# Causal attention in a fused Flamingo block: the mask applied by VectorE and GpSimd instead of mask products on TensorE, and a sign flag read from lower halves

## The edit

- The 512 mask matmuls are gone, in the maxima and in the scores. VectorE reduces a diagonal piece with a `tensor_tensor_reduce` (add a mask from SBUF, take the maximum) and writes the masked scores to SBUF beside it; other pieces keep `tensor_reduce`.
- Masked probabilities are set to zero by GpSimd: an `affine_select` over the first 128 columns of both heads of each diagonal piece, eight for a pair, after ScalarE's exponential and before the products with values.
- GpSimd no longer splits the signs. They are stored to the scratch as loaded, and ScalarE sums the absolute values of their lower 16 bits. Where the flag is set, the last phase reloads and rounds them; SyncE's program now branches on the flag as well.
- GpSimd's other work moves: weight splits of pair n stand between the fourth and fifth select of an iteration; the split of the attention output's weights goes in eight parts over iterations 1 to 8 instead of two in iteration 5; one rounding goes to ScalarE.
- TensorE's order at the start of an iteration: three maxima come ahead of the first scores, and the last group of products of the pair before comes behind the first group of scores instead of ahead of it. Scores of one head wait for that head's maxima only.

```diff
@@ GpSimd
-                def probe(n, e):
-                    eng.wait_ge(sign_in[e].sem, sign_in[e].at(n))
-                    past(eng, sign_out[e], n - 1)
-                    eng.tensor_tensor(SIGN_H[e][:], SIGN[e][:], ONE[:].unsqueeze(2).to_broadcast([P, HF, P]), ALU.mult).then_inc(probed.sem, probed.unit)
-                    eng.wait_ge(probed.sem, probed.at(n, 2 * e + 1))
-                    past(eng, judged, n - 1, e + 1)
-                    eng.tensor_tensor(SIGN_L[e][:], SIGN[e][:], SIGN_H[e][:].bitcast(F32), ALU.subtract).then_inc(probed.sem, probed.unit)
...
+                def keep(v, p):
+                    eng.wait_ge(ex.sem, ex.at(v, 2 * p + 2))
+                    part = PT[p % NPT][:, :, 0:P]
+                    eng.affine_select(part, part, [[0, 2], [1, P]], ALU.is_ge, 0.0, base=0, channel_multiplier=-1).then_inc(kept.sem, kept.unit)
+
+                def between(n):
+                    for e in range(2):
+                        cut_weights(n, e)
+                    if n in WALL_SPLIT_AT:
+                        cut_wall(WALL_SPLIT_AT.index(n))
+                    if n in EXPAND_SPLIT_AT:
+                        cut_expand(EXPAND_SPLIT_AT.index(n))
...
+                for n in range(PAIRS + 1):
+                    for p in DIAG:
+                        if front(n - 1):
+                            keep(n - 1, p)
+                        if front(n) and p == TT - 1:
+                            between(n)
@@ TensorE, maxima
-                    diag = k0 + w == (q + 1) * P
-                    mm = eng.matmul(ps[:, bank, 0:w], ST[0][n % 3][0:STACK, e, q * P:(q + 1) * P], ST[1][n % 3][0:STACK, e, k0:k0 + w],
-                                    start=True, stop=not diag, skip_group_check=True)
-                    if diag:
-                        mm = eng.matmul(ps[:, bank, w - P:w], t["ident_r"][:], t["masks_r"][:, 1], start=False, stop=True,
-                                        skip_group_check=True)
-                    mm.then_inc(mx.sem, mx.unit)
+                    eng.matmul(ps[:, bank, 0:w], ST[0][n % 3][0:STACK, e, q * P:(q + 1) * P], ST[1][n % 3][0:STACK, e, k0:k0 + w],
+                               start=True, stop=True, skip_group_check=True).then_inc(mx.sem, mx.unit)
@@ TensorE, scores (the same two matmuls become one), products and order
-                    if p == 0 and e == 0:
-                        eng.wait_ge(row_dve.sem, row_dve.at(v, 2))
-                        eng.wait_ge(row_act.sem, row_act.at(v, 2))
+                    if p == 0:
+                        eng.wait_ge(row_dve.sem, row_dve.at(v, e + 1))
+                        eng.wait_ge(row_act.sem, row_act.at(v, e + 1))
...
+                    if p in DIAG:
+                        eng.wait_ge(kept.sem, kept.at(v, DIAG.index(p) + 1))
...
-                    if front(n - 2):
-                        weigh_group(n - 2, LAST_GROUP)
...
+                        if g == 0 and front(n - 2):
+                            weigh_group(n - 2, LAST_GROUP)
                         if g and front(n - 1):
                             weigh_group(n - 1, g - 1)
@@ ScalarE
                 def judge(n, e):
-                    eng.wait_ge(probed.sem, probed.at(n, 2 * e + 2))
+                    eng.wait_ge(sign_in[e].sem, sign_in[e].at(n))
                     past(eng, judged, n, e)
-                    eng.activation(SIZE[:], SIGN_L[e][:].rearrange("p f o -> p (f o)").bitcast(F32), ACT.Abs,
+                    eng.activation(SIZE[:], SIGN[e][:].rearrange("p f o -> p (f o)").bitcast(I16)[:, 0::2], ACT.Abs,
                                    accum_out=APART[:, n * 2 + e:n * 2 + e + 1]).then_inc(judged.sem, judged.unit)
@@ VectorE
-                    eng.tensor_reduce(MAXES[:, e, q, k0 // T:k0 // T + 1], ps[:, ring_bank(n, ("max", m)), 0:w], AX.X, ALU.max).then_inc(mx_read.sem, mx_read.unit)
+                    top, scores = MAXES[:, e, q, k0 // T:k0 // T + 1], ps[:, ring_bank(n, ("max", m)), 0:w]
+                    if k0 + w == (q + 1) * P:
+                        past(eng, mx_read, n, m - 2)
+                        eng.tensor_tensor_reduce(MASKED[m % 3][:, 0:w], scores, WIDE_MASK[:, T - w:T], 1.0, -3e38, ALU.add, ALU.max, top
+                                                 ).then_inc(mx_read.sem, mx_read.unit)
+                    else:
+                        eng.tensor_reduce(top, scores, AX.X, ALU.max).then_inc(mx_read.sem, mx_read.unit)
@@ SyncE, transfers
-                def load_weights(e, n):
+                def load_sign(e, n):
+                    past(eng, judged, n - 1, e + 1)
+                    past(eng, sign_out[e], n - 1)
                     eng.dma_start(SIGN[e][:], io["sign"][n:n + 1, :, e * HF:(e + 1) * HF].rearrange("a p f o -> (a p) f o")
                                   ).then_inc(sign_in[e].sem, sign_in[e].unit)
...
                 def store_weights(e, n):
-                    eng.wait_ge(probed.sem, probed.at(n, 2 * e + 2))
-                    eng.dma_start(io["sign_h"][n:n + 1, :, e * HF:(e + 1) * HF].rearrange("a p f o -> (a p) f o"), SIGN_H[e][:].bitcast(F32)
+                    eng.wait_ge(sign_in[e].sem, sign_in[e].at(n))
+                    eng.dma_start(io["sign_s"][n:n + 1, :, e * HF:(e + 1) * HF].rearrange("a p f o -> (a p) f o"), SIGN[e][:]
                                   ).then_inc(sign_out[e].sem, sign_out[e].unit)
```

More of the change, by code:

```diff
@@ L8 @@
 I32 = mybir.dt.int32
+I16 = mybir.dt.int16
 ALU = mybir.AluOpType
@@ L113, in setup_phase @@
         loads = [(pos_i[:], io["pos"]), (inv[:], io["inv_freq"]), (gates[:], io["gates"]),
-                 (idf[:], io["ident"]), (masks[:], io["masks"]),
+                 (idf[:], io["ident"]), (t["mask"][:], io["mask"]),
                  (t["read1_gb"][:], io["read1_gb"])]
@@ L200, in _ @@
                 eng.wait_ge(act_order.sem, act_order.next(0))
-                eng.activation(t["ident_r"][:], idf[:], ACT.Copy)
-                eng.activation(t["masks_r"][:], masks[:], ACT.Copy).then_inc(act_order.sem, 1)
+                eng.activation(t["ident_r"][:], idf[:], ACT.Copy).then_inc(act_order.sem, 1)
                 eng.wait_ge(act_order.sem, act_order.next(0))
@@ L849, in attention_phase @@
         SIGN = [sb(f"sign_raw{a}", [P, HF, P]) for a in range(2)]
-        SIGN_H, SIGN_L = ([sb(f"sign_{k}{a}", [P, HF, P], F32R) for a in range(2)] for k in ("high", "low"))
-        SIZE = sb("sign_low_size", [P, HF * P])
+        WIDE_MASK, MASKED = sb("wide_mask", [P, T]), [sb(f"masked_scores{a}", [P, T]) for a in range(3)]
+        sb("apart_of_sign", [P, 4 * HF * P - 4 * T])
+        SIZE = sb("sign_tail_size", [P, HF * P])
         WRAW = [sb(f"weight_raw{a}", [P, WIDE[a]]) for a in range(2)]
@@ L894, in attention_phase @@
         ready, ones_in = ev("ready", per=3), ev("ones")
+        DIAG = [p for p, x in enumerate(SCP) if x[2] == x[1] * P]
+        kept = ev("diagonal_probs_kept", per=len(DIAG))
         sign_in = [ev(f"sign_in{a}", unit=16) for a in range(2)]
@@ L899, in attention_phase @@
         wall_in, wall_out = ev("wall_in", unit=16), ev("wall_out", unit=16)
-        probed, judged = ev("probed", per=4), ev("judged", per=2)
-        weight_cut, wall_expand_y_cut = ev("weight_cut", per=4), ev("wall_expand_y_cut", per=6)
+        judged = ev("judged", per=2)
+        weight_cut, wall_expand_y_cut = ev("weight_cut", per=4), ev("wall_expand_y_cut", per=2 * HC + 5)
         const_y_in = ev("const_y_in", unit=16)
@@ L912, in attention_phase @@
         ROW_AT, JUDGE_AT = {5: 0, 10: 1}, (5, 8)
-        WALL_SPLIT_AT, EXPAND_SPLIT_AT = 5, 8
+        WALL_SPLIT_AT, EXPAND_SPLIT_AT = tuple(range(1, 1 + 2 * HC)), (10, 11, 12)
         RING, m = [], 0
@@ L970, in load_operands, with load_weights @@
                         eng.dma_start(dst, src).then_inc(loaded[n % 2].sem, loaded[n % 2].unit)
-                def load_weights(e, n):
+                def load_sign(e, n):
+                    past(eng, judged, n - 1, e + 1)
+                    past(eng, sign_out[e], n - 1)
                     eng.dma_start(SIGN[e][:], io["sign"][n:n + 1, :, e * HF:(e + 1) * HF].rearrange("a p f o -> (a p) f o")
                                   ).then_inc(sign_in[e].sem, sign_in[e].unit)
+                def load_weights(e, n):
                     eng.dma_start(WRAW[e][:], io[("mlp_up", "mlp_proj")[e]][n:n + 1].rearrange("a p n -> (a p) n")
@@ L993, in _ @@
                     load_weights(e, 0)
+                    load_sign(e, 0)
                 for a in range(UNITS):
@@ L1006, in _ @@
                         store_heads(n - 2)
-                    if n == PAIRS - 4:
+                    if n == PAIRS - 3:
                         for a in range(2):
                             eng.wait_ge(stored[a].sem, stored[a].at(PAIRS // 4 - 1))
-                        eng.wait_ge(wall_expand_y_cut.sem, wall_expand_y_cut.at(k=4))
+                        eng.wait_ge(wall_expand_y_cut.sem, wall_expand_y_cut.at(k=2 * HC + 3))
```

(101 more changed lines are left out.)

1 line of the change is left out of this document (removed).

## The program it belongs to

```python
def attention(qkv_in, qkv_w, pos):            # b = 2, l = 1024, NH = 16 heads, HD = 32
    ...
    scores = jnp.einsum('bqhd,bkhd->bhqk', q, k) / np.sqrt(HD).astype(np.float32)
    mask = jnp.tril(jnp.ones((l, l), dtype=bool))
    scores = jnp.where(mask, scores, jnp.float32(-1e+30))
    p = jax.nn.softmax(scores, axis=-1)
    o = jnp.einsum('bhqk,bkhd->bqhd', p, v)
    return o.reshape(b, l, H)
...
# signs: 2048 x 2048, every element +1.0 or -1.0
sign = jnp.where(w >= 0, 1.0, -1.0).astype(jnp.float32)
```

## The kernel as it stood

| | |
|---|---|
| time, median of 3 runs | 2141.85 us (2139.91 to 2142.38) |
| profiled execution, span | 2139.6 us |
| TensorE matmul busy | 1926.9 us, 90% |
| VectorE busy | 1314.8 us, 61% |
| ScalarE busy | 891.5 us, 42% |
| GpSimd busy | 478.7 us, 22% |
| moved by DMA | 464.72 MB, mean 217 GB/s |

### Its profile

One profiled execution on the slowest core, in us unless ns is written; L12 is line 12 of the kernel. 1 busy time (PEld: TensorE's weight loads), 2 busy tenths in 40 slices (PEclk: granted clock), 3 DMA queues, 4 the chain that ended last, 5 costly groups with the idle time before them and its releaser, 6 DMA issues.

```text
span 2139.6 us, 25304 instructions
## 1 busy us (share of the span) xinstructions
PE 1926.9 (90%) x9818; PEld 1357.8 (63%) x9818; DVE 1314.8 (61%) x1403; ACT 891.5 (42%) x1191; POOL 478.7 (22%) x362
## 2 busy tenths in 40 slices
PE   4789888999999962799899999999999999989997
PEld 0344446666666642577677776777776777666776
DVE  5476767666466559577567468467478467577100
ACT  4646654577577660351361530261430261432000
POOL 0013442778667800000000011100011100011110
PEclk8889998799899986899999999999999999999999
DMA  7547357999999723456558558667568667658676
GB/s 263 163 111 219 118 156 170 307 315 292 324 272 317 244 83 144 172 212 257 206 210 318 190 172 254 208 250 293 189 174 248 212 246 278 239 163 231 159 174 134
DMA packets 156283, 464.72 MB, mean 217 GB/s; under 512 B 34176, under 2 KB 34816, under 8 KB 138752
## 3 DMA queue, kind: packets, MB, share of 16 engines
q1 hardware_dynamic: 123568, 324.16, 47.8%
q0 software_dynamic: 30432, 128.46, 19.4%
q10 hardware_dynamic: 2160, 10.43, 1.4%
HBM read 323.79 MB, written 139.20 MB: 216 GB/s over the span
## 4 chain that ended last, share of the span: by engine, by line
PE 42%; DMA 7%; DVE 7%; ACT 4%; issue 2%; SPq 0%; POOLq 0%; POOL 0%; DVEq 0%; ACTq 0%
PE ps L1946 15%; PE ps L1756 8%; PE ps L1758 7%; PE ps L1757 7%; DMA sign_h<-sign_h_scratch 5%; DMA up<-up_s_scratch 2%; PE ps L1815 1%; PE ps L1824 1%; ACT L1975 1%; DVE Y L2272 1%; PE ps L1865 1%; PE ps L1853 1%; PE ps L1776 1%; DVE hidden L2221 0%; DVE hidden L2218 0%
## 5 line engine op out<-in xcount | busy, mean ns | idle before, releaser
L1946 PE MATMUL ps<-XH,sign_h 128*128 128x512 f32 x768 | 309.2, 403 | 18.3 <-DMA sign_h<-sign_h_scratch 13.3
L1946 PE MATMUL ps<-XL,sign_h 128*128 128x512 f32 x768 | 302.3, 394 | 0.0
L1296 DVE TENSOR_REDUCE maxes<-ps 128x1 f32<-128x512 f32 (+3 forms) x384 | 191.3, 551 | 108.7 <-PE ps L1088 69.8
L1200 ACT ACTIVATE probs<-ps 128x512 f32<-128x512 f32 (+3 forms) x384 | 178.4, 490 | 116.7 <-PE ps L1115 91.0
L1756 PE MATMUL ps<-ZH,up 128*128 128x512 f32 x512 | 204.5, 399 | 15.6 <-DVE ZL L2301 8.9
L1758 PE MATMUL ps<-ZH,up 128*128 128x512 f32 x512 | 200.5, 392 | 0.0
L1757 PE MATMUL ps<-ZL,up 128*128 128x512 f32 x512 | 200.4, 391 | 0.0
L1946 PEld LDWEIGHTS ps<-XH,sign_h 128*128 128x128 f32 x768 | 146.0, 190 | 66.7 <-DMA sign_h<-sign_h_scratch 17.5
L1946 PEld LDWEIGHTS ps<-XL,sign_h 128*128 128x128 f32 x768 | 146.1, 190 | 31.6 <-issue 1.9
L1669 POOL DMA_DIRECT2D out<-product_scaled x64 | 55.9, 873 | 446.1 <-DVE product_scaled L2370 446.1
L1130 PE MATMUL ps<-probs,values 128*32 128x512 f32 (+3 forms) x768 | 136.2, 496 | 0.0
(11 more groups left out here) (366 smaller groups left out, 4203.5 us busy)
## 6 DMA issues: line engine op xcount, KB each, us to landing
sign_h<-sign_h_scratch SPq DMA_DIRECT2D x256, 256.0 KB, 4.2
up<-up_s_scratch SPq DMA_DIRECT2D x58, 1024.0 KB, 6.2
proj<-proj_s_scratch SPq DMA_DIRECT2D x58, 640.0 KB, 3.9
X<-in_x_read POOLq DMA_DIRECT2D x16, 1024.0 KB, 9.0
xn_scratch<-X SPq DMA_DIRECT2D x16, 1024.0 KB, 14.6
sign_raw<-in_sign SPq DMA_DIRECT2D x32, 512.0 KB, 8.5
sign_h_scratch<-sign_high SPq DMA_DIRECT2D x32, 512.0 KB, 7.3
up_s_scratch<-weight_split SPq DMA_DIRECT2D x16, 1024.0 KB, 5.8
```

The source lines that it names most:

```text
L1200: eng.activation(PT[p % NPT][:, e, 0:w], ps[:, score_bank(v, p, e), 0:w], ACT.Exp, scale=HD ** -0.5).then_inc(ex.sem, ex.unit)
L1296: eng.tensor_reduce(MAXES[:, e, q, k0 // T:k0 // T + 1], ps[:, ring_bank(n, ("max", m)), 0:w], AX.X, ALU.max).then_inc(mx_read.sem, mx_rea ...
L1946: mm = eng.matmul(ps[:, sign_bank(m)], s[q][:, f], x[:, n], start=n + w == 0, stop=n == NF - 1 and w == len(operands) - 1, skip_group_chec ...
```

## A guess before measuring

TensorE was taken to bound attention, with DMA a close second. Removed masks gave 33 us, less 11 for transfers, 22, less 1 for the branch: 2121 us, 8 times in 10 between 2100 and 2141.

## Measured

Run time stayed within half a per cent, down by 0.36%.

The changed kernel took 2137.44 us (median of 16 runs, 2123.3 to 2146.9) against 2145.52 us for the kernel before (16 runs, 2139.91 to 2153.28): a ratio of 0.9964, with a 95% interval of 0.995 to 0.9978. That is 7.7 us of 2145.5, where 21 were forecast. The profiled execution of the first comparison has a span of 2145.2 us, near the slow end of the 16 runs; its undisturbed iterations last as long as those of the second comparison's trace, its long ones are worse.

A forecast was written before the change was run, and what follows sets the result against it.

The forecast's parts named there:

- TensorE sets the pace of attention, beside VectorE with 8 us free: Attention stage: TensorE busy 24.98 of 25 us sets the pace; VectorE, busy 16.67, has 8 us free.
- 512 masks at 65 ns are 33 us, all on the path: Attention on TensorE: 32 mask products removed from each of 16 pairs of heads, 0.065 us of issue each, 33 us.
- The replacements on VectorE and GpSimd cost little and are off the path: Attention: maximum with addition lasts about 685 ns, like the old reduction; eight selects on GpSimd take 4 to 8 us.
- The fear that it would hold the products up: Selects of 2 us or more, or queued behind weight splits, make GpSimd set the pace: about 2158 us; slower 0.08.
- A third off, 11 us: Attention transfers: a faster TensorE calls for some 320 GB/s instead of 290, so a third of the 33 us is lost.
- The wait of 4.13 us for operands: Attention: TensorE's wait for one late transfer, then clock 0.68 over 25 us; may stay or recur, about 10 us each.
- 1 us for the branch in SyncE's program in the last phase: Sign reloads: their new branch costs 1 us, taken off the gain.

The follow-up runs named there:

- the second comparison: Changed kernel run again, unaltered, against the kernel before on another chip, shared with the follow-up runs: 2132.83 us beside 2145.43, ratio 0.9929.

## Looking back

### Why the forecast had the direction right and the size wrong

The main cause of the small gain is this: about half of what the masks cost TensorE was hidden behind VectorE, so that leaving them out was worth 16 us and not 33 (2129.26 us beside 2145.43), and a new order of the sign transfers gave 11.4 us of that back (2132.83 us with it, 2121.41 with a second buffer for the signs). The measured gain is 7.7 us (ratio 0.9964, 0.995 to 0.9978) in one comparison and 12.6 us between the medians, 15 by the ratio (0.9929, 0.9903 to 0.9955), in the one that the other runs share. The two parts leave 5 us and so do not add up to these 12.6. The 16 us are known only as 11 to 28, and no run isolates the rest of the change (the selects, GpSimd without the signs, the spread splits, TensorE's new order); what of it gained time stays open.

1. **TensorE sets the pace of attention, beside VectorE with 8 us free: half true.** Before, TensorE was busy 24.98 of 25 us; after, 24.27 in an undisturbed stretch and 15.7 of 25 in a disturbed one. But in the stretches where the masks stood VectorE was at its own pace already, as the next point shows.

2. **512 masks at 65 ns are 33 us, all on the path: the step that failed first.** The 65 ns is right as the distance between two starts. But the products for the maxima and for the scores go into two rings of three PSUM banks, and each piece of 512 columns takes VectorE 0.69 us to reduce. In the stretches where these products are issued, TensorE without masks is ahead of VectorE and waits for a bank.

   An estimate from distances of starts in the traces: a product of 512 columns for the maxima and one for the scores take TensorE 0.28 us each, 0.56 together and 0.70 with a mask behind either, and VectorE starts a reduction of 512 columns every 0.61 us; so of the two masks' 0.14 us only about 0.09 can be had.

   Leaving out the 512 masks of the kernel before and nothing else shortened an iteration from 22.99 to 21.72 us and the time by 16 us (ratio 0.991, 0.9871 to 0.995). TensorE's weight loads then waited 11.4 us for VectorE's reductions of the maxima from 443 to 540 us, beside 3.2 us with the masks. In the changed kernel an iteration lasts 22.03 us, also with a second buffer for the signs and their sum one iteration later. On top of these two edits, making VectorE read half of the columns brought it to 20.57 (one execution); making ScalarE take half of the exponentials, only to 21.92 (one execution).

   VectorE was busy 16.4 to 17.6 of 25 us (470 to 495 us) wherever it read all columns. Its free 8 us lie elsewhere in the iteration, beside the products with the values, and help nothing here. The kernel before, first a stretch of those products, then one of maxima and scores (us busy of TensorE, its weight loads, VectorE, ScalarE and GpSimd, then clock, DMA share, GB/s):

```profile
649.20:653.20 4.00, 4.00 (x50) 1.46 (x48) 1.27 (x2) 1.81 (x3) 3.84 (x4) 1.00 0.99 300
653.20:661.40 8.20, 8.20 (x63) 6.93 (x60) 7.01 (x16) 5.86 (x12) 3.26 (x2) 1.00 1.01 344
```

   VectorE has 2.73 of 4.00 us free in the one and 1.19 of 8.20 in the other, most of that ahead of its first reduction. The waits of the kernel with both edits show the same. TensorE's weight loads, 443 to 550 us:

```profile
PEld ps L1110 <- DVE maxes L1330: 7.4, 23, 0.5
...
PEld ps L1110 <- DVE maxes L1327: 3.4, 13, 0.3
```

   and of the one in which VectorE reads half, 443 to 540 us:

```profile
PEld ps L1110 <- DVE maxes L1331: 0.8, 4, 0.2
...
PEld ps L1119 <- DVE maxes L1328: 0.3, 1, 0.3
```

   Each single wait is 0.5 us at most, and there are 36 of them in less than five iterations: a list of the longest single waits does not show it.

3. **The replacements on VectorE and GpSimd cost little and are off the path: right in the costs.** The maximum with addition took 686 ns, the plain one 688. The select took 406 ns, eight a pair, 3.2 us, less than the 4 to 8 us forecast. The fear that it would hold the products up came true once in one trace, for 1.77 us. But VectorE is on the path (point 2). An undisturbed iteration of the changed kernel, 22.03 us, is 0.31 us longer than with nothing but the masks left out (21.72); whether the read of the accumulator, the selects or the new order makes these 0.31 us, no run shows.

4. **A third off, 11 us, as the transfers are near their bandwidth: a number near the mark by luck, for a reason that did not hold.** The DMA share of 1.00 at 290 GB/s was taken for a near ceiling. With VectorE's half work the same transfers ran at 347 GB/s over 25 us, and at 335 over four whole iterations, where the same kernel with VectorE's full work moved 309. What did cost time was the order of waits. SyncE issues all transfers in one order, and the change lets it load signs only after the store of the signs before has landed, out of the same buffer: it stood 164.5 of 345 us on that. Before, it had stood about as long on GpSimd's splits, from 395 to 740 us:

```profile
SPq L983 <- POOL weight_split L1051: 84.8, 27, 4.0
SPq L980 <- POOL sign_low L1044: 72.0, 27, 5.3
```

   So the sum of its waits does not tell the cost. What comes late behind them does: TensorE waited 8.7 us for Q and K (4.1 before), and ScalarE, which did not wait for signs before, 18.0 us (395 to 745 us, and then the kernel with two buffers):

```profile
ACT sign_tail_size L1235 <- DMA sign_raw<-in_sign: 18.0, 7, 10.3
```

```profile
ACT sign_tail_size L1234 <- DMA sign_raw<-in_sign: 5.4, 1, 5.4
```

   With two buffers for each half of the signs the kernel took 2121.41 us, 11.4 below the changed one on the same chip (ratios 0.9869 and 0.9929 to the kernel before), and long iterations of 31.4, 27.1 and 25.5 us shrank to one of 27.5.

5. **What the forecast did not see at all: the sum of the signs moved one iteration ahead.** In ScalarE's program the changed kernel has `if front(n) and p in JUDGE_AT` in place of `if front(n - 1) and p in JUDGE_AT`. ScalarE asks for the signs of pair 0 at about 372 us, and they land at 381; the copy of the row maxima stands behind that, TensorE's bank behind the copy, and the start of attention loses 7 to 9 us (TensorE waits 7.13 and 8.41 us in two traces of the changed kernel and 8.08 with two buffers). The Trainium skill, PSUM — Partial Sum Buffer, section "Engine vs sequencer instructions", calls the queues of ScalarE, VectorE and GpSimd strict FIFO; the trace agrees: exponentials whose scores were ready from 613.0 us on stood behind a wait of 10.34 us and began at 622.43 us. When the sum was put back by one iteration on top of the two buffers the stand went, but only 1.2 us of time with it (2120.18 beside 2121.41 us), which these runs can't tell from nothing; an iteration of 29.6 us with a wait for operands (3.11 us) took its place.

6. **The wait of 4.13 us for operands "may stay or recur, at about 10 us each": long iterations recurred, mostly by another wait.** The kernel before had one iteration of 34.7 us; the changed one had 32.3 and 30.6, the second trace 31.4 and 27.1. In the longest of either trace TensorE waited for ScalarE, 9.2 and 7.6 us, which waited for signs; the waits for operands were 3.8 us at most. The longest of the changed kernel lies, as the one of before does, behind the store of the split weights of the attention output and the load of the expansion matrix, 3.5 MB on top. The iteration there is the longest but for the first few in every kernel measured, from 22.9 to 34.7 us; that these bytes are the reason was not tested.

7. **1 us for the branch in SyncE's program in the last phase: not settled.** From the last pair's maxima to the end the traces need 1399.2 us before and 1401.6, 1396.4, 1396.5 and 1405.6 us in kernels with the branch; the scatter hides it.

With the second sign buffers and the sum put back by one iteration the kernel took 2120.18 us. That is close to the forecast 2121, but by luck and not by its reasoning: there the masks had 33 us and the transfers took 11 back, and the kernel before stood at 2141.85 us, not at 2145.43.

### What to carry to other kernels

Price a removed matmul by the distance of starts only if the reader of its bank keeps up in that same stretch: compare TensorE's time from start to start with the reader's in that stretch, not the busy shares of a whole iteration. When a diff drops an intermediate buffer, follow what the freed step had decoupled: here a store and the next load came to share one buffer, in a queue that issues everything else too. And look for work that moved by one iteration in an in-order queue; its data may not be there yet.

### What the runs showed of the hardware

A DMA share of 1.00 was no ceiling: from 470 to 495 us the same kinds of transfers moved 280, 313 and 347 GB/s at shares of 1.00 to 1.03 in the changed kernel, with the second buffers and the late sum, and with VectorE's half work on top. The Trainium skill, DMA: Bandwidth & Descriptors, section "Where 436 GB/s comes from", puts the limit for transfers between HBM and SBUF at about 358 GB/s for a core; the 347 GB/s of this stretch stay below it, but shorter stretches go beyond: the kernel before without masks moved 404 GB/s from 661.0 to 674.4 us. There the measurement decides. A `tensor_tensor_reduce` with an addition from SBUF runs on VectorE as fast as a plain reduction from PSUM at 128, 256, 384 and 512 columns (286, 417, 550 and 686 ns beside 283, 417, 550 and 685), plus a read of its accumulator of 83 ns that mostly hides. GpSimd's `affine_select` of 256 columns, in place, took 396 to 411 ns in the 256 uses of two traces.
